# Graph layer on eight cores: the set-up's output projection in split form, remainders on GpSimd, a new order of the set-up

**Profile.** One profiled execution on the slowest core, in us unless ns is written; L12 is line 12 of the kernel. 1 busy time (PEld: TensorE's weight loads), 2 busy tenths in 40 slices (PEclk: granted clock), 3 DMA queues, 4 the chain that ended last, 5 costly groups with the idle time before them and its releaser, 6 DMA issues.

```text
span 332.9 us, 6402 instructions; the slowest of 8 cores (331.4 to 332.9 us)
## 1 busy us (share of the span) xinstructions
PE 320.3 (96%) x2281; PEld 293.7 (88%) x2281; DVE 297.4 (89%) x544; ACT 227.0 (68%) x414; POOL 23.6 (7%) x47
## 2 busy tenths in 40 slices
PE   6999999999999999999999999999999999999990
PEld 5775885499999999999999999999999889889990
DVE  2489999899999999999999999999949778797986
ACT  3676653577679787978787778866636257599762
POOL 0000000000000000000000000000000425221233
PEclk9999999999999999999999999999999999999997
DMA  7999699999998999999999998797000000000001
GB/s 166 305 312 293 188 309 319 330 314 318 295 326 233 308 328 332 335 320 316 301 325 322 310 315 298 188 280 229 0 7 0 2 0 0 3 33 2 0 33 63
DMA packets 21415, 69.56 MB, mean 209 GB/s; under 512 B 2178, under 2 KB 7042, under 8 KB 17284
## 3 DMA queue, kind: packets, MB, share of 16 engines
q1 hardware_dynamic: 21380, 69.12, 66.1%
HBM read 68.05 MB, written 1.06 MB: 208 GB/s over the span
## 4 chain that ended last, share of the span: by engine, by line
PE 92%; DVE 2%; ACT 2%; DMA 2%; issue 1%; POOLq 0%; POOL 0%; SPq 0%; DVEq 0%; ACTq 0%
PE ps L792 18%; PE ps L788 18%; PE ps L789 18%; PE ps L409 4%; PE ps L132 4%; PE ps L1130 3%; PE ps L1132 3%; PE ps L1131 3%; PE ps L134 3%; PE ps L133 3%; PE ps L1142 2%; PE ps L1153 2%; PE ps L1155 2%; PE ps L1154 2%; DMA early_xt_raw<-xt_own 2%; PE ps L390 1%
## 5 line engine op out<-in xcount | busy, mean ns | idle before, releaser
L788 PE MATMUL ps<-ring_g_hi,ring_w_hi 128*128 128x258 f32 x504 | 122.9, 282 | 0.0
L789 PE MATMUL ps<-ring_g_lo,ring_w_hi 128*128 128x256 f32 x504 | 122.2, 281 | 0.0
L828 ACT ACTIVATE ring_w_hi<-ring_m 128x1024 fp32r<-128x1024 f32 x64 | 67.8, 1060 | 40.7 <-DVE ring_m L896 21.1
L788 PEld LDWEIGHTS ps<-ring_g_hi,ring_w_hi 128*128 128x128 f32 x504 | 94.9, 188 | 0.3 <-issue 0.2
L789 PEld LDWEIGHTS ps<-ring_g_lo,ring_w_hi 128*128 128x128 f32 x504 | 94.7, 188 | 0.2 <-issue 0.2
L896 DVE SCALAR_TENSOR_TENSOR ring_m<-he,q_all,ring_adj 128x1024 f32<-128x1024 f32 x64 | 81.8, 1278 | 0.0
L902 DVE SCALAR_TENSOR_TENSOR ring_w_lo<-ring_m,ring_w_hi 128x1024 fp32r<-128x1024 f32 x64 | 77.9, 1218 | 0.7 <-ACT ring_w_hi L828 0.7
L792 PE MATMUL ps<-ring_g_hi,ring_w_lo 128*128 128x258 f32 x504 | 70.8, 282 | 0.0
L792 PEld LDWEIGHTS ps<-ring_g_hi,ring_w_lo 128*128 128x128 f32 x504 | 64.7, 189 | 0.0
L815 ACT ACTIVATE ring_x_in<-ring_x_in,f_all 128x256 f32<-128x256 f32 x64 | 31.9, 500 | 0.0
L566 DVE SCALAR_TENSOR_TENSOR early_junk<-ps,early_x_sb 128x256 f32<-128x256 f32 x64 | 23.0, 416 | 0.0
(11 more groups left out here) (215 smaller groups left out, 544.5 us busy)
## 6 DMA issues: line engine op xcount, KB each, us to landing
ring_adj<-adj_chunks SPq DMA_DIRECT2D x32, 1024.0 KB, 9.6
early_x_sb<-x_chunks SPq DMA_DIRECT2D x16, 512.0 KB, 11.0
ring_x_in<-x_chunks SPq DMA_DIRECT2D x32, 256.0 KB, 10.1
ring_xt_slot<-xt_slices SPq DMA_DIRECT2D x16, 512.0 KB, 11.4
early_xt_raw<-xt_own SPq DMA_DIRECT2D x4, 256.0 KB, 5.6
long_W_hz_raw<-W_hz SPq DMA_DIRECT2D x1, 1024.0 KB, 11.8
late_g_w_raw<-g_w SPq DMA_DIRECT2D x1, 1024.0 KB, 14.5
late_fe_w_raw<-fe_w SPq DMA_DIRECT2D x2, 512.0 KB, 11.2
```

The lines of the kernel that those rows point to most:

```text
L788: nc.tensor.matmul(ps[:, s, 0:FE], w, g_hi[:, c % GC, k], start=begin, stop=False)
L789: nc.tensor.matmul(ps[:, s, 0:F], w, g_lo[:, c % GC, k], start=False, stop=False)
L828: nc.scalar.activation(w_hi[:, t % WS], m[:, t % MS], ACT.Relu).then_inc(sem["w_hi"], 1)
```

**Timings so far.**

- median of 3 runs: 336.67 us (335.43 to 337.88)
- the profiled execution's own time: 334.82 us
- its span, slowest core (core 6): 332.9 us; all cores 331.4 to 332.9 us
- mean granted TensorE clock: 0.991 to 0.995
- busy: TensorE, VectorE, ScalarE, GpSimd: 320.3, 297.4, 227.0, 23.6 us
- chain that ended last, share of TensorE: 92%
- 0 to 66.94 us: TensorE, VectorE, ScalarE busy: 63.00, 53.19, 38.25 us
- 66.94 to 320 us: TensorE, VectorE, ScalarE busy: 253.05, 234.53, 184.84 us
- DMA busy share 0 to 66.94 us, 66.94 to 320 us: 0.91, 0.63

**Task.**

```python
Wh = h @ W
e = Wh @ a_src + (Wh @ a_dst).T                    # 8192 x 8192 scores
e = where(adj > 0, where(e > 0, e, 0.2 * e), -9e15)
h_attn = softmax(e, axis=1) @ Wh
h_enh = silu(_ln(Wh @ fe1_w + fe1_b)) @ fe2_w + fe2_b
B, C, dt = split(Wh @ W_bcdt + b_bcdt, 3)          # 128 columns each
Asm = softmax(dt + A, axis=1)
ab = Asm * B @ abp_w + abp_b
hs = Wh * ab                                       # h0 in the kernel
h_part, z = split(hs @ W_hz + b_hz, 2)             # 512 columns each
u = h_part * silu(z) + h_part * D
hs = (u @ out_w + out_b) * (1 + C @ cp_w + cp_b)
g = sigmoid(silu(_ln(concat(h_attn, hs) @ g1_w + g1_b)) @ g2_w + g2_b)
out = _layernorm(x + _ln(g * h_attn + (1 - g) * hs + h_enh))
```

**Change tried.** The output projection takes the split form: `out_w` and `u` each get a high part and a remainder, and a product is three fp32r matmuls in place of one fp32 matmul. The remainders of `W_hz`, `out_w` and `u` are made by GpSimd; ScalarE makes the high parts of `out_w` and `u`. The exponentials `e` of the softmax and `h0` are written in place in PSUM instead of to SBUF. `W_hz` is loaded behind the first half chunk of x instead of behind the second. The orders of work on TensorE, ScalarE and VectorE and the turn of the PSUM banks are new, a load of the Exp table is placed by hand-written order (`exp_table`), and two later steps wait for the output projection, since `u_hi` lies in memory that they write.

```diff
--- before.py
+++ after.py
@@ -67,12 +67,13 @@
 
 EARLY = {"W": (FK, F), "W_bcdt": (FK, 3 * S), "W_hz": (FK, 2 * DI), "out_w": (DK, F)}
 LATE = {"g1_w": (GK, G1), "fe1_w": (FK, DI), "g2_w": (GK, F), "fe2_w": (DK, F)}
-HALVES = {"W": 1, "dt": 3, "b": 4, "W_hz": 5}
-
-
-JOBS = [("wh", 0), ("wh", 1), ("dt", 0), ("wc", 0), ("dt_turn", 0), ("dt", 1), ("b", 0), ("b", 1), ("a_turn", 0), ("dt_turn", 1), ("abp", 0),
-        ("sc", 0), ("a_turn", 1), ("sc", 1), ("abp", 1), ("hz0", 0), ("hz1", 0), ("hz2", 0), ("hz3", 0),
-        ("hz0", 1), ("hz1", 1), ("hz2", 1), ("hz3", 1), ("out", 0), ("max", 0), ("ext", 0), ("out", 1)]
+HALVES = {"W": 1, "dt": 3, "b": 4, "W_hz": 5, "out_w": 7}
+POOL_LOWS = {"W_hz": 1, "out_w": 3, "u": 4}
+
+
+JOBS = [("wh", 0), ("wh", 1), ("dt", 0), ("wc", 0), ("dt_turn", 0), ("b", 0), ("dt", 1), ("a_turn", 0), ("b", 1), ("dt_turn", 1), ("abp", 0), ("sc", 0),
+        ("sc", 1), ("hz0", 0), ("a_turn", 1), ("hz1", 0), ("abp", 1), ("hz2", 0), ("hz3", 0), ("hz0", 1), ("hz1", 1), ("hz2", 1), ("hz3", 1), ("out", 0),
+        ("max", 0), ("ext", 0), ("out", 1)]
 JOB_BANKS = {"wh": FK, "abp": FK, "out": FK} | {f"hz{m}": 2 for m in range(DK)}
 
 HALF = SCAN // 2
@@ -213,9 +214,6 @@
     for n, (k, c) in EARLY.items():
         if n != "W":
             arena = second if n in ("W_hz", "out_w") else first
-            if n == "out_w":
-                raw[n] = arena.place(n, [P, k, c])[:, :, :]
-                continue
             hi[n] = arena.place(n + "_hi", [P, k, c], F32R)
             lo[n], at = arena.overlaid(n, [P, k, c])
             raw[n] = at[:, :, :]
@@ -233,7 +231,10 @@
     nmx, es, rec = (st[:, :, i, :] for i in range(3))
     wh_at = second.at
     wh = long("wh", [P, GROUPS, FK, COLS])
+    sz_at = second.at
     sz = long("sz", [P, GROUPS, DK, COLS])
+    u_lo = long("u_lo", [P, GROUPS, DK, COLS], F32R, over=sz_at)
+    u_hi = early("u_hi", [P, GROUPS, DK, COLS], F32R)
     c1 = long("c1", [P, GROUPS, COLS])
 
     h0_hi, h0_lo = [long("h0_hi", [P, FK, COLS], F32R)], [long("h0_lo", [P, FK, COLS], F32R)]
@@ -274,9 +275,9 @@
         weight("W_bcdt")
         sp.dma_start(wct[:, :], d["wct"]).then_inc(sem["in_small"], 16)
         sp.dma_start(abp_w[:, :], d["abp_w"]).then_inc(sem["in_small"], 16)
-        scan(0), scan(1)
+        scan(0)
         weight("W_hz")
-        for h in range(2, SLOTS):
+        for h in range(1, SLOTS):
             scan(h)
         weight("out_w")
         for h in range(SLOTS, TILES // HALF):
@@ -295,6 +296,23 @@
         pool.wait_ge(sem["consts"], 2)
         nc.gpsimd.affine_select(out=ident[:, :], in_=ident[:, :], compare_op=ALU.not_equal, fill=1.0,
                                 base=0, pattern=[[-1, P]], channel_multiplier=1).then_inc(sem["consts"], 1)
+
+        def low_hz(k):
+            pool.wait_ge(sem["weight_hi"], HALVES["W_hz"] + k)
+            nc.gpsimd.tensor_tensor(lo["W_hz"][:, k], raw["W_hz"][:, k], hi["W_hz"][:, k].bitcast(F32), ALU.subtract).then_inc(sem["pool_lows"], 1)
+
+        def low_out():
+            pool.wait_ge(sem["weight_hi"], HALVES["out_w"])
+            nc.gpsimd.tensor_tensor(lo["out_w"][:, :, :], raw["out_w"], hi["out_w"][:, :, :].bitcast(F32), ALU.subtract).then_inc(sem["pool_lows"], 1)
+
+        def u_low(g, m):
+            pool.wait_ge(sem["u_hi"], g * DK + m + 1)
+            nc.gpsimd.tensor_tensor(u_lo[:, g, m], sz[:, g, m], u_hi[:, g, m].bitcast(F32), ALU.subtract).then_inc(sem["pool_lows"], 1)
+
+        low_hz(0), low_hz(1), low_out()
+        for g in range(GROUPS):
+            for m in range(DK):
+                u_low(g, m)
 
     def tensor(pe):
         outs, out_made = {}, [0, 0]
@@ -371,7 +389,7 @@
         def dt_turn(g):
             pe.wait_ge(sem["dta"], g + 1)
             pe.wait_ge(sem["consts"], 3)
-            out = bank(pe, "dt_turn", g, 0, "e", (g + 1) * GS)
+            out = bank(pe, "dt_turn", g, 0, "asm", 2 * g + 2)
             for s in range(GS):
                 last = nc.tensor.transpose(out[:, s * S:(s + 1) * S], dta[:, g, s * P:(s + 1) * P], ident[:, :])
             last.then_inc(sem["dt_turned"], 1)
@@ -387,11 +405,11 @@
             pe.wait_ge(sem["in_small"], 32)
             pe.wait_ge(sem["ab"], g + 1)
             for b in range(FK):
-                nc.tensor.matmul(bank(pe, "abp", g, b, "h0", g * FK + b + 1), abp_w[:, b * P:(b + 1) * P], bb[:, g], start=True, stop=True).then_inc(sem["abp_mm"], 1)
+                nc.tensor.matmul(bank(pe, "abp", g, b, "h0_lo", g * FK + b + 1), abp_w[:, b * P:(b + 1) * P], bb[:, g], start=True, stop=True).then_inc(sem["abp_mm"], 1)
 
         def hz(g, m, halves=(0, 1)):
             def parts(k):
-                pe.wait_ge(sem["weight_lo"], HALVES["W_hz"] + k)
+                pe.wait_ge(sem["pool_lows"], POOL_LOWS["W_hz"] + k)
                 pe.wait_ge(sem["h0_hi"], g * FK + k + 1)
                 pe.wait_ge(sem["h0_lo"], g * FK + k + 1)
             for half, at, reader, signal in ((0, DI + m * P, "sz", "z_mm"), (1, m * P, "u", "h_mm")):
@@ -400,13 +418,18 @@
                             FK, slice(at, at + P), parts).then_inc(sem[signal], 1)
 
         def out_part(g, upto):
-            pe.wait_ge(sem["in_out_w"], 16)
             if out_made[g] == 0:
                 outs[g] = [bank(pe, "out", g, b, "hs", g * FK + b + 1) for b in range(FK)]
             for k in range(out_made[g], upto):
-                pe.wait_ge(sem["u"], g * DK + k + 1)
+                pe.wait_ge(sem["u_hi"], g * DK + k + 1)
+                pe.wait_ge(sem["pool_lows"], POOL_LOWS["out_w"])
                 for b in range(FK):
-                    last = nc.tensor.matmul(outs[g][b], raw["out_w"][:, k, b * P:(b + 1) * P], sz[:, g, k], start=(k == 0), stop=(k == DK - 1))
+                    cols = slice(b * P, (b + 1) * P)
+                    nc.tensor.matmul(outs[g][b], hi["out_w"][:, k, cols], u_hi[:, g, k], start=(k == 0), stop=False)
+                    nc.tensor.matmul(outs[g][b], lo["out_w"][:, k, cols], u_hi[:, g, k], start=False, stop=False)
+                pe.wait_ge(sem["pool_lows"], POOL_LOWS["u"] + g * DK + k)
+                for b in range(FK):
+                    last = nc.tensor.matmul(outs[g][b], hi["out_w"][:, k, b * P:(b + 1) * P], u_lo[:, g, k], start=False, stop=(k == DK - 1))
                 last.then_inc(sem["out_mm"], 1)
             out_made[g] = upto
 
@@ -422,10 +445,10 @@
             out = bank(pe, "ext", 0, 0, "loc", 6)
             nc.tensor.matmul(out[:, 0:2], one[0:2].broadcast_to([2, P]), both[0:2, :], start=True, stop=True).then_inc(sem["max_mm"], 1)
 
-        warm_up(), project(0, 0), fill(4), project(1, 0), fill(3), project(0, 1), project(1, 1), wd_row()
-        dt(0), constants(), dt_turn(0), dt(1), b_part(0), b_part(1), a_turn(0), dt_turn(1), abp(0), sc_rows(0), a_turn(1), sc_rows(1), abp(1)
-        hz(0, 0), hz(0, 1), hz(0, 2), hz(0, 3), hz(1, 0), hz(1, 1), hz(1, 2), hz(1, 3)
-        out_part(0, 3), turn_extremes(), out_part(0, 4), spread_extremes(), out_part(1, 4)
+        warm_up(), project(0, 0), fill(4), project(1, 0), fill(3), project(0, 1), project(1, 1), wd_row(), dt(0), constants(), dt_turn(0), b_part(0)
+        dt(1), a_turn(0), b_part(1), dt_turn(1), abp(0), sc_rows(0), sc_rows(1), hz(0, 0), a_turn(1), hz(0, 1), abp(1), hz(0, 2), hz(0, 3), hz(1, 0)
+        hz(1, 1), hz(1, 2), hz(1, 3), out_part(0, 1), out_part(0, 2), turn_extremes(), out_part(0, 3), spread_extremes(), out_part(0, 4)
+        out_part(1, 1), out_part(1, 2), out_part(1, 3), out_part(1, 4)
 
     def scalar(act):
         def high_W(k):
@@ -440,6 +463,18 @@
             act.wait_ge(sem["in_W_hz"], 16)
             nc.scalar.copy(hi["W_hz"][:, k], raw["W_hz"][:, k]).then_inc(sem["weight_hi"], 1)
 
+        def high_out():
+            act.wait_ge(sem["in_out_w"], 16)
+            nc.scalar.copy(hi["out_w"][:, :, :], raw["out_w"]).then_inc(sem["weight_hi"], 1)
+
+        def u_high(g, m):
+            act.wait_ge(sem["u"], g * DK + m + 1)
+            nc.scalar.copy(u_hi[:, g, m], sz[:, g, m]).then_inc(sem["u_hi"], 1)
+
+        def exp_table():
+
+            nc.scalar.activation(dt_b[:, :], dt_b[:, :], ACT.Exp, scale=0.0)
+
         def xt_high(g, k):
             act.wait_ge(sem[f"in_xt{g * FK + k}"], 16)
             nc.scalar.copy(xt_hi[:, g, k], xt_raw[:, g, k]).then_inc(sem["xt_hi"], 1)
@@ -469,14 +504,12 @@
         def softmax(g):
             act.wait_ge(sem["nmx"], g + 1)
             for s in range(GS):
-                nc.scalar.activation(e[:, g, s, :], made("dt_turn", g)[:, s * S:(s + 1) * S], ACT.Exp, bias=nmx[:, g, s:s + 1],
+                nc.scalar.activation(made("dt_turn", g)[:, s * S:(s + 1) * S], made("dt_turn", g)[:, s * S:(s + 1) * S], ACT.Exp, bias=nmx[:, g, s:s + 1],
                                      accum_out=es[:, g, s:s + 1]).then_inc(sem["e"], 1)
 
         def h0_high(g, b):
             act.wait_ge(sem["h0"], g * FK + b + 1)
-            if g:
-                act.wait_ge(sem["h0_lo"], g * FK)
```

(47 more changed lines are left out.)

**Effect.** Run time went down by 0.52%.

| | before | changed |
|---|---|---|
| median, slowest core | 335.98 us (334.23 to 337.88, 20 runs) | 334.0 us (from 332.71 up, 20 runs) |
| ratio to before | 1 | 0.9948, 95% interval 0.9929 to 0.9967 |
| the profiled execution's own time | 334.82 us | 334.25 us |
| spans of the eight cores | 331.4 to 332.9 us | 328.9 to 331.9 us |

The kernel got faster by 0.5%, about 1.75 us by the ratio. The median of before over 20 runs is 0.7 us lower than the one over 3 runs from which the prediction started. The spans are the first hint: before they lie within 1.5 us of each other, after within 3.0 us.

The account below looks back on a forecast made before the run. TensorE was taken to set the pace in the set-up, the first 67 us. Split 2.9 us plus gaps made 3.2 to 3.5 us; 336.7 - 3.2 = 333.5, with waits 333.6 us, range 332.0 to 335.9.

Parts of the forecast that it names:

- main term: Output projection on TensorE: 48 split matmuls of 0.23 us, 11.0 us instead of 13.95 us, about 2.9 us less.
- one step on VectorE: End of set-up: VectorE, handing W_hz remainders to GpSimd and filling two waits, makes its first attention weight 3 us sooner.
- The small gaps: TensorE in the set-up: 0.28 us wait before the dt product given back, perhaps as much again in small gaps.
- the named risk: GpSimd remainders in the set-up: likely stall of some tenths; at half rate hz about 6 us late, time about 340 us.

**Why the prediction held, and which terms were off.**

The prediction gave 333.6 us, 3.1 us below the 336.7 us that it started from; the kernel took 334.0 us. Its direction and its main term hold, the split of the output projection, which is all on TensorE's path; one step on VectorE failed on half of the cores. Part of the closeness is luck: it counted 3.2 us off a median of 336.7 us, while the kernel before measured 335.98 us in the longer comparison, and the measured gain was 2.0 us by the medians and 1.75 us by the ratio of 0.9948 (0.9929 to 0.9967).

Two spans of time are used below. The time from wd runs from the product that makes the row `wd`, whose start is set by the core's first loads, to the first remainder matmul of the attention; the projection's stretch runs from its first matmul to the attention's first. The extremes are the largest and smallest of the scores that VectorE makes from x.

**The main cause of the gain is the split of the output projection.** With the split alone taken out of the changed kernel the ratio to the kernel before rose to 1.0002 (0.9979 to 1.0025), and on cores that hardly waited for x the time from wd went from 49.9 to 50.2 us up to 52.4 to 52.6 us.

**Size of the split term: 2.9 us foretold, 2.19 us at most measured on the projection's stretch.** It counted 48 matmuls of 0.23 us, 11.0 us, against 13.95 us. The eight steps indeed take 1.39 us each, 11.1 us. What was left out are the two tiny matmuls of the extremes in the middle: the old 13.95 us held them, the new 11.0 us did not. The shortest stretch was 11.76 us, so some 0.7 us go to the tiny matmuls and the restarts behind them. A smaller amount came back that was not counted: behind plain fp32 matmuls the second attention matmul starts 0.5 us after the first (65.53 and 66.05 us without the split), behind fp32r ones 0.12 us after it (66.13 and 66.25 us).

**The small gaps: about 0.3 to 0.6 us foretold, 0.6 to 0.7 us measured.** Without the split, but with the new orders, a core that didn't wait for x took 52.4 us from wd to the attention against 53.1 us before.

**Those terms together are right for half of the cores.** 3.2 us was foretold, and cores 0, 2, 5 and 6 gained 2.9 to 3.3 us. That the sum is closer than its terms is luck: the split term was too large, and the restart and the gaps gave more than was counted.

**The step that failed is that VectorE's first attention weight would come 3 us sooner.** Counted from wd it came about 4 us sooner on core 6 (45.8 us against 49.8 us on the slowest core before), but only 1.6 us sooner on the slowest core (48.2 us). The prediction took the relief of VectorE (the W_hz remainders and filled waits) as sufficient and never asked what feeds it. On cores 1, 3, 4 and 7 VectorE waited 2.2 to 2.9 us for x, TensorE waited 1.2 to 1.8 us for the extremes, and the time from wd was 51.5 to 51.9 us. The metric is the slowest core, so these cores set it: the latest start of the attention went only from 67.5 to 66.2 us.

**Why x comes late.** The queue that issues the loads waits for two rows that ScalarE copies and for their store, 11.0 us in all on the slowest core, with six of the sixteen half chunks of x (512 KB each) still behind it. The DMA engines run dry meanwhile (share 0.61 from 30 to 40 us) and are full afterwards (0.99), too late. With the wait and the store removed and every broadcast byte in place the share was 0.95 to 1.01, VectorE's waits for x were gone except 0.7 us or less before the first score, and the projection's stretch was 12.1 us on all eight cores; the ratio was 0.9906 (0.9872 to 0.9939). With the whole round trip moved behind three more half chunks the time from wd was 49.8 to 50.7 us, yet VectorE still waited 0.6 to 1.6 us on four cores for the half chunk that then came next. The standstill was there before too (7.8 + 2.5 us), but on seven of eight cores VectorE was slow enough for x to stay ahead; speeding VectorE up exposed it.

**It is not TensorE's idle time as such.** With TensorE's transpose of the extremes moved one step of the projection later the ratio was 0.9966 (0.9936 to 0.9997) and the wait moved to the next small matmul.

**GpSimd was the named risk; it cost little, and not where it was looked for.** Scaling by width from a 256-column operation gave up to 3.2 us for each half of W_hz and 1.6 us for a block of u. The trace of the slowest core has 2.4 us and 1.28 us:

```profile
22.16 4.74 POOL L302 TENSOR_TENSOR long_W_hz_lo<-long_W_hz_raw,long_W_hz_hi 128x1024 fp32r<-128x1024 f32 x2 [20.66 <-ACT long_W_hz_hi L464]
...
52.48 1.29 POOL L310 TENSOR_TENSOR long_u_lo<-long_sz,early_u_hi 128x512 fp32r<-128x512 f32 x1 [1.66 <-ACT early_u_hi L472]
```

W_hz was ready at 26.9 us and the first hz matmul went at 28.37 us without a wait. Three durations, 0.80, 1.28 and 2.4 us for 256, 512 and 1024 columns, grow by less than the width, and scaling by width overrates that. The last block of u was ready at 64.96 us, 0.7 us before the first matmul that reads it (65.67 us), and the new copies and remainders of u and out_w took 19 us in all, not 16, beside TensorE. What GpSimd did cost is a wait that the prediction didn't have: on the cores with x on time VectorE's tiny operation between the two small matmuls ended only with GpSimd's u remainders, 1.27 us in place of 0.22 us, and TensorE waited 0.28 us for it, so that the projection's stretch there is 12.1 us and not 11.76 us.

**What stays open.** How much the slowest core would gain with x on time: the kernel with the round trip moved later measured 0.9937 and the one without the wait 0.9906, with intervals that overlap that of the changed kernel, and the mean span of all cores fell from 330.2 to 330.0 and 329.7 us. The start of the wd product, which differs by up to 3.8 us between cores (12.6 to 16.4 us over the profiles), sets the slowest core as much as anything in this change. Three of the four latest starts (15.9, 16.3 and 16.4 us) followed some us at half the full TensorE clock between 7 and 13 us, the fourth (16.0 us) did not, so what the clock adds there is open. In 17 of 45 runs of the kernel before, and in 6 of 28 of the changed one, the longest core was one with a mean granted clock of 0.988 or less, and such cores are 2.1 to 2.9 us longer on average than the others; where their clock fell is not shown, as these runs have no traces. Why some cores run short and others don't is settled only in part. The late ones are those whose DMA engines ran driest (0.47 to 0.61 against 0.77 to 0.83), but the store of the rows took 2.3 to 2.5 us on three of them and 1.1 us on the fourth, as on the cores that weren't late. The loading of W_hz one half chunk earlier was not undone alone.

**What to carry to other kernels.**

When a change relieves an engine, ask what feeds that engine, and look there for a load queue that waits for a result in the middle of its loads: it costs little while the consumer is slow and shows once it is faster. Here, moving such a dependent round trip later made the shortage smaller and moved it to the next load behind it (0.6 to 1.6 us on four cores); what cleared it was a queue that doesn't wait. With several cores and the slowest as the metric, read each core from its own first loads on; a gain on half of the cores may hardly show in the time. When a profile names no releaser for an idle time ("issue"), look at what the instruction reads before taking the wait as gone. And when a stretch is priced anew, price all that lies in it: here two tiny matmuls took a quarter off the term.

**What the runs showed of the hardware.**

VectorE and GpSimd hold each other up. Changed kernel, core 3, VectorE and GpSimd in order of time:

```profile
62.52 1.27 DVE L932 SCALAR_TENSOR_TENSOR ring_m<-he,q_all,ring_adj 128x1024 f32<-128x1024 f32 x1
62.83 2.13 POOL L310 TENSOR_TENSOR long_u_lo<-long_sz,early_u_hi 128x512 fp32r<-128x512 f32 x1 [2.97 <-ACT early_u_hi L472]
64.26 1.25 DVE L944 TENSOR_TENSOR ring_g_lo<-ring_x_in,ring_g_hi 128x512 fp32r<-128x512 f32 x1 [0.46 <-ACT ring_g_hi L858]
```

The u remainder takes 1.28 us elsewhere, here 2.13 us: it starts while VectorE's operation with two SBUF inputs runs. VectorE's g_lo takes 0.68 us in the kernel before, here 1.25 us, and ends about 0.55 us after the u remainder, as if it had waited for its end at 64.96 us. The same shows in the tiny operation of the extremes: 0.22 us before, 0.70 us on core 3, where GpSimd is busy from 57.33 us, and 1.27 us on core 2, where it ends with GpSimd's second remainder (56.71 and 56.70 us). The Trainium skill, page "SBUF — State Buffer", section "Who interferes with whom", says that a VectorE instruction with two SBUF inputs and a GpSimd instruction that reads SBUF share a read interface, and that the second to issue waits for the first to finish. The first two durations agree with it. The scores, whose one input is in PSUM, stayed at 419 ns on average against 416 ns before.

A GpSimd subtraction of 1024 fp32 columns took 2.4 us against VectorE's 1.22 us.

TensorE's granted clock can fall on one core and stay on another after the same idle time: with the transpose of the extremes later, TensorE was busy for 0.27 of 2 us on cores 3 and 7; core 3 then got 0.61 and 0.53 of the full clock for 4 us, core 7 all of it.
